# Router logits in a mixture-of-experts block: a product of the transposed x2, or 16 more columns of the mixing product

## The chip, the cores and the metric

The kernel runs on one core of a Trainium2 chip. The metric is device time in microseconds (us) of one launch, as the median of several runs; lower is better. One further execution was taken with the hardware profiler, and every row quoted below comes from it.

## What is computed

The input is x of shape (32, 256, 128) in float32: 32 batch elements of 256 tokens, 128 features each. Cut to what matters here:

```python
x = layernorm(x + attention(x))                  # causal, 8 heads, low-rank keys and values
n1 = layernorm(x) * g1 + be1
x2 = x + n1 + (n1 @ mix_w + mix_b)
flat = layernorm(x2) * g2 + be2                  # tokens x 128
probs = softmax(flat @ router_w)                 # tokens x 8 experts
topw, topi = top_k(probs, 2)
y = sum over the two experts of topw * (silu(flat @ w1[e] + b1[e]) @ w2[e] + b2[e])
out = layernorm(x + x2 + y)                      # x being the first layernorm's result
```

The router's logits are `flat @ router_w`: one row of 8 per token.

## The kernel before, in words

**Stages.** The kernel first sets up folded weights, then runs an attention stage over the 32 batch elements, and in the same loop the two layer norms, the mixing product, the router's choice and the sending of each token's row to a queue in HBM by expert. After a tail that drains this pipeline comes the expert stage (71 blocks of 256 rows), and after that a last pass with the final layer norm.

**Order of the work.** Each engine's program is written by hand. `in_fours` calls an engine's `step(b)` for b = -2 to 31; steps 12 to 27 are a hardware loop whose body holds four steps. Semaphores order the engines among each other, `wait(engine, semaphore, value)` being a wait in that engine's queue. A step b works on several batch elements at once: scores and softmax of b and b+1, the output projection of b-2, the first norm and the mixing of b-3, the second norm's statistics and the logits of b-4, and the routing of a pair of elements, half of it in an even and half of it in an odd step. The scores lie in four PSUM banks (`scores`, X in the code) that a half step fills, reads and frees again; four further banks (R) pass in the order of `RING` through all the other products. `readers` says who has to be done with a bank before TensorE may write it again.

**The path of the scores.** In each half step TensorE writes the scores (`scores`, L711 to L721), VectorE takes their row maxima (`maxes`, L1243 and L1244), VectorE and ScalarE subtract them and move the result to SBUF (`subtract`, L1253, L1255 and L1057), and only then may TensorE write the next scores. VectorE's step is: maxes and subtract of the second group, then a first stretch (second norm's statistics, `latents` L1268, routing), maxes and subtract of the first group of the next element, then a second stretch (`reciprocals` L1262, `second_norm` L1300, `first_norm` L1313, `router` L1278, first norm's statistics L1286 and L1289, routing).

**The path of the logits.** With a mean-free row c (`cen`, 128 features), the factors `rs1[:, 0]` and `rs1[:, 1]` from its variance, `m1` = g1 * (identity + mix_w) and `c1` a constant row, x1 = c * rs1[0], `x1c` = x1 + c1 and x2 = (c @ m1) * rs1[1] + x1c. GpSimd makes `cen`, `rs1`, `x1`, `x1c` and x1 + x2. TensorE transposes `cen` (L836), ScalarE copies it to `cenT`, TensorE multiplies it by `m1` (`mixed`, L846), and VectorE makes x2 from the bank (L1300). In the next step TensorE transposes x2 (L856), ScalarE copies it to `x2T` (L1067), TensorE multiplies it by `rgc`, 128 x 8, router_w with g2 folded in and its mean taken off (L799, written into the bank of the values `v`), and VectorE makes the logits, product * r2 + rb, out of that bank (L1278). r2 comes from GpSimd (L546). The tail has the same in written-out calls: `end_x2`, `end_logits`, `end_norm`.

## Time and profile before

| | us |
|---|---|
| median of 3 runs | 814.78 |
| lowest and highest run | 813.42, 815.6 |
| profiled execution, its own time | 815.32 |
| its span in the profile | 813.3 |
| busy in the span: TensorE (PE), weight loads (PEld) | 691.5 (85%), 613.6 (75%) |
| busy in the span: VectorE (DVE), ScalarE (ACT), GpSimd (POOL) | 615.6 (76%), 521.2 (64%), 483.7 (59%) |
| attention stage with its tail, expert stage, last pass | about 0 to 496, 496 to 760, 760 to 813 |

The profile names an instruction by its line in the kernel (L1243), its engine and what it writes and reads (out<-in). An engine works its queue in order. "Idle before <-X" is how long the engine stood before an instruction and whose end released it; "issue" is idle time for which the profile shows no releaser. Busy time counts instructions only, and small dependent instructions leave short gaps between them, so the starts of instructions tell more than the busy share. The time of one launch is the span plus some 2 us around it.

### The profile page before, as it was taken

The page shows a single profiled execution, that of the slowest core. Times are in us where ns is not written, and L with a number is a line of the kernel's source. Part 1 is how long each engine was busy: PE and PEld are TensorE (multiplying, and loading weights), DVE is VectorE, ACT ScalarE, POOL GpSimd, SP SyncE. Part 2 cuts the span into 40 slices and gives each one's busy share as a digit, 9 for nine tenths or more (in the row PEclk, how much of TensorE's full clock was granted, in tenths as well). Part 3 has the DMA queues.
Part 4 walks back from the last instruction along what each step waited for, and adds up shares of the span by engine and source line. Part 5 has one row for each costly group of instructions (what it writes and reads, how often), then busy time and mean ns, then how long its engine had stood idle before and what let it go on. Part 6 is the DMA issues. An engine that isn't in the chain of part 4 may idle for free.

```text
span 813.3 us, 28678 instructions
## 1 busy us (share of the span) xinstructions
PE 691.5 (85%) x8227; PEld 613.6 (75%) x8228; DVE 615.6 (76%) x2179; ACT 521.2 (64%) x1289; POOL 483.7 (59%) x700
## 2 busy tenths in 40 slices
PE   6799999999999999999996734999999999998000
PEld 5677888878887878787885733999999999998000
DVE  2546699889989989899987756677777777766685
ACT  2567777777777777777775132666666666664155
POOL 3004357777777777777777663455555555556475
PEclk9899999999999999999999555999999999999555
DMA  3014343522212121222212113222222222221585
GB/s 83 21 30 119 82 117 96 143 60 64 76 55 70 48 77 48 70 58 66 70 49 60 51 35 113 69 73 77 70 79 77 76 75 70 66 78 45 180 267 174
DMA packets 78075, 65.84 MB, mean 81 GB/s; under 512 B 20020, under 2 KB 64543, under 8 KB 78009
## 3 DMA queue, kind: packets, MB, share of 16 engines
q1 hardware_dynamic: 69368, 47.95, 21.9%
q0 software_dynamic: 8640, 17.06, 6.4%
q8 instruction: 34, 0.56, 0.3%
q14 instruction: 33, 0.26, 0.1%
HBM read 41.04 MB, written 24.84 MB: 81 GB/s over the span
## 4 chain that ended last, share of the span: by engine, by line
PE 49%; issue 15%; DVE 14%; POOL 13%; DMA 3%; ACT 2%; SPq 1%; DVEq 1%; POOLq 1%; ACTq 0%
PE bank L1015 16%; PE scores L1003 4%; PE scores L1004 4%; PE bank L736 4%; PE scores L1005 4%; POOL queue_scratch L528 4%; PE bank L751 2%; DVE negm L1244 2%; POOL r L647 2%; PE bank L991 2%; PE scores L711 2%; PE bank L755 2%; PE bank L777 2%; PE bank L787 2%; ACT diff L1057 1%
## 5 line engine op out<-in xcount | busy, mean ns | idle before, releaser
L631 POOL DMA_INDIRECT y_scratch<-yb,dest x142 | 137.9, 971 | 119.9 <-DVE gate_b L1624 94.8
L1171 ACT ACTIVATE hT<-scores,b_cur 128x256 f32<-128x256 f32 x284 | 111.3, 474 | 75.1 <-PE scores L1005 74.1
L1047 ACT ACTIVATE probsT<-bank 128x512 f32<-128x512 f32 x192 | 113.3, 609 | 44.5 <-PE bank L736 44.5
L1015 PE MATMUL bank<-w_sb,hT 128*128 x1136 | 138.3, 275 | 0.0
L1015 PEld LDWEIGHTS bank<-w_sb,hT 128*128 128x128 f32 x1136 | 132.3, 192 | 0.0
L736 PE MATMUL bank<-ident,diff 128*128 128x128 f32 x768 | 117.4, 283 | 2.1 <-ACT ys L1073 1.3
L1243 DVE TENSOR_REDUCE negm<-scores 128x4 f32<-128x1024 f32 x64 | 78.3, 1223 | 31.6 <-PE scores L721 30.1
L736 PEld LDWEIGHTS bank<-ident,diff 128*128 128x128 f32 x768 | 84.1, 142 | 21.4 <-issue 13.4
L1057 ACT ACTIVATE diff<-scores,negm 128x256 f32<-128x256 f32 (+1 forms) x256 | 86.9, 433 | 6.6 <-DVE negm L1244 6.5
L1003 PE MATMUL scores<-zT_hi,w_cur 128*128 128x256 f32 x284 | 86.7, 305 | 0.0
L528 POOL DMA_INDIRECT queue_scratch<-rows_all,slots x64 | 65.3, 1020 | 26.5 <-issue 20.4
L1004 PE MATMUL scores<-zT_lo,w_cur 128*128 128x256 f32 x284 | 80.8, 284 | 0.0
L1005 PE MATMUL scores<-zT_hi,w_cur 128*128 128x256 f32 x284 | 80.4, 283 | 0.0
L528 POOL DMA_INDIRECT queue_scratch<-stage,slots x64 | 64.8, 1012 | 24.7 <-issue 15.7
L1630 DVE CAST w_cur<-w_sb 128x512 fp32r x71 | 32.4, 457 | 51.0 <-issue 31.6
L751 PE MATMUL bank<-probsT,v_sb 128*32 128x256 f32 (+1 forms) x1024 | 66.6, 332 | 0.6 <-DVE logits L1278 0.4
L561 POOL TENSOR_TENSOR cen<-a_sb,mv 128x256 f32<-128x256 f32 x29 | 18.2, 628 | 81.8 <-DVE mv L1289 81.2
L755 PE MATMUL bank<-probsT,ones_col 128*32 128x256 f32 (+1 forms) x1024 | 65.0, 326 | 0.0
L1073 ACT COPY ys<-bank 128x512 f32<-128x512 f32 x64 | 38.6, 603 | 28.5 <-PE bank L755 28.5
L711 PE MATMUL scores<-k_sb,q_sb 32*128 32x256 f32 x512 | 45.7, 424 | 12.8 <-ACT diff L1057 10.6
L1004 PEld LDWEIGHTS scores<-zT_lo,w_cur 128*128 128x128 f32 x284 | 55.0, 194 | 0.0
L1003 PEld LDWEIGHTS scores<-zT_hi,w_cur 128*128 128x128 f32 x284 | 54.7, 193 | 0.4 <-ACT w_cur L1180 0.4
(226 smaller groups left out, 1699.0 us busy)
## 6 DMA issues: line engine op xcount, KB each, us to landing
xb<-queue_scratch SPq DMA_DIRECT2D x71, 132.0 KB, 2.1
rec_bc<-recips_scratch SPq DMA_DIRECT2D x128, 64.0 KB
yv<-y_scratch SPq DMA_DIRECT2D x32, 256.0 KB, 3.1
xq<-in_L_attn_x SPq DMA_DIRECT2D x32, 128.0 KB, 2.4
xr<-in_L_attn_x SPq DMA_DIRECT2D x32, 128.0 KB, 2.4
w_sb<-in_L_ffn_w SPq DMA_DIRECT2D x16, 256.0 KB
out<-o_sb SPq DMA_DIRECT2D x16, 256.0 KB, 2.5
y_scratch<-yb,dest POOLq DMA_INDIRECT x142
```

The costliest lines, as they stand in the source:

```text
L528: pool.indirect_dma_start(out=queue_d, out_offset=bass.IndirectOffsetOnAxis(ap=slots[:, q.parity, k, t:t + 1], axis=0), in_=row, in_offset ...
L631: pool.indirect_dma_start(out=y_d, out_offset=bass.IndirectOffsetOnAxis(ap=dest[:, p, m:m + 1], axis=0), in_=yb[:, p, m, :], in_offset=Non ...
L736: ins = tr(o[:, r * P:(r + 1) * P], diff[:, g, r, at:at + P], ident[:])
L751: mm(o[LAT * r:LAT * (r + 1), at:T], v_sb[:, p, n, g, :], pt, start=first, stop=not first, skip_group_check=True)
L755: ins = mm(o[LAT * r:LAT * (r + 1), T + at:2 * T], ones_col[:], pt, start=False, stop=not first, skip_group_check=True)
L1003: mm(o, hi, zT_hi[:, p], start=True, stop=False)
L1004: mm(o, hi, zT_lo[:, p], start=False, stop=False)
L1005: ins = mm(o, lo, zT_hi[:, p], start=False, stop=True)
L1015: ins = mm(bank[4 + p][:, m * P:(m + 1) * P], hT[:, p, f, m * P:(m + 1) * P], w2_sb[:, bass.ds(e, 1), f, :].rearrange("p e d -> p (e d)"), ...
L1047: nc.scalar.activation(probsT[:, g, f].rearrange("p r k -> p (r k)"), ring(f"f{f}", g, c)[:], ACT.Exp).then_inc(exp_done, 1)
L1057: ins = nc.scalar.activation(diff[:, g, r, at:at + n], X[:, r, at:at + n], ACT.Identity, bias=negm[:, g, t, r:r + 1])
L1171: nc.scalar.activation(hT[:, p, f, :], bank[2 * p + f // 2][:, (f % 2) * BLOCK:(f % 2 + 1) * BLOCK], ACT.Silu, bias=b1_cur[:, p, f:f + 1]) ...
```

## The change

The mixing product gets 16 columns more. `m1` becomes the first 128 columns of `m1x`, 128 x 144; the next 8 hold `rgc`, the last 8 hold `m1 @ rgc` (`m1r`). `c1r` = c1 @ rgc is a constant. All are set up once, in steps 0 and 1: two transposes and two small products on TensorE, one copy on ScalarE, two on VectorE. Since x2 @ rgc = (c @ m1 @ rgc) * rs1[1] + (c @ rgc) * rs1[0] + c1 @ rgc, VectorE now makes `pre` from the mixing bank with two small instructions for each of the two token tiles (`half_logits` ahead of x2, `all_logits` behind it), and the logits later from `pre` in SBUF (`finish_logits`). The transposes of x2, ScalarE's copy to `x2T` and the products with `rgc` go, in the loop and in the tail, with their semaphores; `pre_dve` is new. The bank of the mixing product is free when `pre` is done, no longer when x2 is; the bank of the values no longer waits for the logits; GpSimd's `rs1` waits for the `pre` of the element before.

```diff
-        m1 = sb("m1", [P, P])
+        WIDE = P + 2 * EXPERTS
+        m1x = sb("m1x", [P, WIDE])
+        m1, rgc, m1r = m1x[:, 0:P], m1x[:, P:P + EXPERTS], m1x[:, P + EXPERTS:]
+        c1r = sb("c1r", [P, EXPERTS])
...
-        x2T = sb("x2T", [P, T], part=attention)
+        pre0 = sb("pre0", [P, QT, EXPERTS], part=attention)
+        pre = sb("pre", [P, 2, QT, EXPERTS], part=attention)
...
-        RING = ("f0 k q f1 pv f2 x2t ct", "f0 f1 pv f2 v m1 wvo xt")
+        RING = ("f0 k q f1 pv f2 free ct", "f0 f1 pv f2 v m1 wvo xt")
...
-                "v": (v_read, 1, 1, 1), "m1": (b_dve, -3, B_DVE, 2), "xt": (xt_read, 2, 1, 1),
+                "v": (v_read, 1, 1, 1), "m1": (pre_dve, -3, 2 * QT, 2 * QT), "xt": (xt_read, 2, 1, 1),
...
-            if name == "v":
-                found.append((lg_read, b.shift(-4), 1, 1))
...
                 wait(pool, a_pool, c.n(A_POOL, 3))
+                if c.shift(-1).exists():
+                    wait(pool, pre_dve, c.n(2 * QT))
...
-                if old.exists():
-                    wait(pe, x2t_read, old.n(1, 1))
-                    for t in range(QT):
-                        at = 2 * GROUPS * LAT + t * EXPERTS
-                        ins = mm(o[:, at:at + EXPERTS], x2T[:, t * P:(t + 1) * P], rgc[:], start=True, stop=True)
-                    ins.then_inc(lg_done, 1)
...
-                    ins = mm(o[:, t * P:(t + 1) * P], cenT[:, t * P:(t + 1) * P], m1[:], start=True, stop=True)
+                    ins = mm(o[:, t * WIDE:(t + 1) * WIDE], cenT[:, t * P:(t + 1) * P], m1x[:], start=True, stop=True)
...
-            def x2_to_columns(c, b):
...
-                d = b.shift(-4)
-                move(d, x2t_read, b, "x2t", 0, x2T[:], x2t_done, lg_done, d.n(1))
...
             def router(c, b):
                 if c.exists():
-                    if b.shift(1).exists():
-                        wait(dve, v_read, b.shift(1).n(1, 1))
-                    wait(dve, lg_done, c.n(1, 1))
+                    wait(dve, pre_dve, c.n(2 * QT, 2 * QT))
                     wait(dve, b_pool, c.n(B_POOL, 3))
...
+                    finish_logits(c)
+
+            def finish_logits(c):
+                for t in range(QT):
+                    ins = v.scalar_tensor_tensor(logits[:, c.parity, t], pre[:, c.parity, t], r2[:, t:t + 1], rb[:],
+                                                 ALU.mult, ALU.add)
+                ins.then_inc(lg_read, 1)
+
+            def half_logits(c, o):
+                for t in range(QT):
+                    at = t * WIDE + P + EXPERTS
+                    v.scalar_tensor_tensor(pre0[:, t], o[:, at:at + EXPERTS], rs1[:, 1, t:t + 1], c1r[:],
+                                           ALU.mult, ALU.add).then_inc(pre_dve, 1)
+
+            def all_logits(c, o):
+                wait(dve, pre_dve, c.n(2 * QT, QT))
+                wait(dve, lg_read, c.n(1, -1))
+                for t in range(QT):
+                    at = t * WIDE + P
+                    v.scalar_tensor_tensor(pre[:, c.parity, t], o[:, at:at + EXPERTS], rs1[:, 0, t:t + 1], pre0[:, t],
+                                           ALU.mult, ALU.add).then_inc(pre_dve, 1)
...
                     o = ring("m1", 1, b)
+                    half_logits(c, o)
                     for t in range(QT):
...
+                    all_logits(c, o)
```

VectorE, second stretch of a step, between the subtraction of the scores and the first norm's statistics; before:

```order
L1255 TENSOR_TENSOR diff<-scores,negm 128x2x128
L1262 RECIPROCAL recips<-sums 128x16
L1300 SCALAR_TENSOR_TENSOR x<-bank,rs,x1c 128x128 x2
L1313 TENSOR_TENSOR a_sb<-bank,xr 128x256
L1278 SCALAR_TENSOR_TENSOR logits<-bank,r,rb 128x8 x2
L1286 BN_STATS st<-a_sb 128x6 x2
L1289 BN_AGGR mv<-st 128x2 x2
```

and now:

```order
L1220 TENSOR_TENSOR diff<-scores,negm 128x2x128
L1227 RECIPROCAL recips<-sums 128x16
L1250 SCALAR_TENSOR_TENSOR pre<-bank,rs,c1r 128x8 x2
L1280 SCALAR_TENSOR_TENSOR x<-bank,rs,x1c 128x128 x2
L1258 SCALAR_TENSOR_TENSOR pre<-bank,rs,pre 128x8 x2
L1294 TENSOR_TENSOR a_sb<-bank,xr 128x256
L1243 SCALAR_TENSOR_TENSOR logits<-pre,r,rb 128x8 x2
L1265 BN_STATS st<-a_sb 128x6 x2
L1268 BN_AGGR mv<-st 128x2 x2
```

Four instructions of 128x8 stand around x2's two, and the two of the logits read `pre` in SBUF in place of the bank.

TensorE, the end of a step's first half and the places behind it (REGISTER_ALU is the sequencer's work for a wait); before:

```order
L736 MATMUL bank<-ident,diff 128x128 x4
L856 MATMUL bank<-ident,x 128x128 x2
L59 REGISTER_ALU x2
L836 MATMUL bank<-ident,cen 128x128 x2
...
L799 MATMUL bank<-rgc,x2T 128x8 x2
L803 MATMUL bank<-wkv_sb,xT 128x64 x2
L59 REGISTER_ALU
L846 MATMUL bank<-m,cenT 128x128 x2
```

and now:

```order
L741 MATMUL bank<-ident,diff 128x128 x4
L59 REGISTER_ALU x2
L834 MATMUL bank<-ident,cen 128x128 x2
...
L801 MATMUL bank<-wkv_sb,xT 128x64 x2
L59 REGISTER_ALU
L844 MATMUL bank<-m1x,cenT 128x144 x2
```

Two transposes and two products of 8 columns are gone from each step, and the mixing products are 144 columns wide.

## Rows read from the trace of the kernel before

**Rows 1.** Busy by stretch: us, busy (x) of PE, PEld, DVE, ACT, POOL; clock, DMA share, GB/s

```profile
115.11:430.46 315.35, 308.48 (x4493) 254.34 (x4495) 283.65 (x877) 239.06 (x589) 238.27 (x371) 1.00 0.27 72
```

**Rows 2.** Waits, 190 to 430 us, VectorE and TensorE: us in total, times, longest

```profile
DVE ylT L1268 <- DMA rec_bc<-recips_scratch: 0.7, 2, 0.4
DVE a_sb L1313 <- PE bank L825: 0.3, 1, 0.3
...
PE scores L711 <- ACT diff L1057: 3.9, 9, 0.6
```

**Rows 3.** VectorE in order of time: start, duration; the maxima that open steps 7 and 31

```profile
115.11 1.22 DVE L1243 TENSOR_REDUCE negm<-scores 128x4 f32<-128x1024 f32 x1
...
430.46 1.22 DVE L1243 TENSOR_REDUCE negm<-scores 128x4 f32<-128x1024 f32 x1
```

**Rows 4.** VectorE in order of time, second stretch of one even step

```profile
296.83 0.24 DVE L1262 RECIPROCAL recips<-sums 128x16 f32<-128x16 f32 x1
296.99 0.52 DVE L1300 SCALAR_TENSOR_TENSOR x<-bank,rs,x1c 128x128 f32<-128x128 f32 x2
297.42 0.41 DVE L1313 TENSOR_TENSOR a_sb<-bank,xr 128x256 f32<-128x256 f32 x1
297.75 0.35 DVE L1278 SCALAR_TENSOR_TENSOR logits<-bank,r,rb 128x8 f32<-128x8 f32 x2
298.02 0.48 DVE L1286 BATCH_NORM_STATS2 st<-a_sb 128x6 f32<-128x128 f32 x2
298.65 0.25 DVE L1289 BATCH_NORM_AGGREGATE mv<-st 128x2 f32<-128x6 f32 x2 [0.16 <-issue]
```

**Rows 5.** VectorE in the tail: two small instructions that read SBUF alone

```profile
458.07 0.16 DVE L1493 TENSOR_SCALAR ve<-mv 128x2 f32<-128x2 f32 x1
458.13 0.16 DVE L1494 TENSOR_SCALAR ve<-mv 128x2 f32<-128x2 f32 x1
```

**Rows 6.** TensorE's weight loads in order of time, an odd step

```profile
302.94 0.25 PEld L856 LDWEIGHTS bank<-ident,x 128*128 128x128 f32 x2
303.16 0.25 PEld L836 LDWEIGHTS bank<-ident,cen 128*128 128x128 f32 x2
...
307.41 0.53 PEld L799 LDWEIGHTS bank<-rgc,x2T 128*128 128x128 f32 x4
307.85 0.53 PEld L803 LDWEIGHTS bank<-wkv_sb,xT 128*128 128x128 f32 x4
308.30 0.53 PEld L846 LDWEIGHTS bank<-m,cenT 128*128 128x128 f32 x4
```

**Rows 7.** TensorE and VectorE in order of time: last part of the scores, their maxima

```profile
298.03 0.32 PE L721 MATMUL scores<-chunk_bf,mask_bf 32*128 32x64 bf16 x16
...
299.53 1.23 DVE L1243 TENSOR_REDUCE negm<-scores 128x4 f32<-128x1024 f32 x1
```

**Rows 8.** GpSimd and VectorE in order of time, around one overlap

```profile
290.94 0.72 POOL L575 TENSOR_TENSOR x1c<-x,c 128x256 f32<-128x256 f32 x1 [0.18 <-POOL x L572]
...
291.09 0.63 DVE L1347 TENSOR_TENSOR equal<-gate,top_w 128x32 f32<-128x32 f32 x1
```

**Rows 9.** VectorE by line and form, 190 to 430 us: count, busy, mean ns, idle

```profile
L1347 DVE TENSOR_TENSOR equal<-gate,top_w 128x32 f32<-128x32 f32 x9 | 5.8, 642 | 0.3
...
L1369 DVE TENSOR_TENSOR picked<-second_hot,place 128x32 f32<-128x32 f32 x9 | 4.6, 515 | 0.3
L1367 DVE TENSOR_TENSOR picked<-first_hot,place 128x32 f32<-128x32 f32 x9 | 4.2, 469 | 0.3
...
L1352 DVE SCALAR_TENSOR_TENSOR gate<-first_hot,gate 128x32 f32<-128x32 f32 x9 | 1.7, 192 | 0.3
```

**Rows 10.** GpSimd in order of time: the centring of two elements, one pair of steps apart

```profile
300.48 0.63 POOL L561 TENSOR_TENSOR cen<-a_sb,mv 128x256 f32<-128x256 f32 x1
...
326.57 0.64 POOL L561 TENSOR_TENSOR cen<-a_sb,mv 128x256 f32<-128x256 f32 x1
```

**Rows 11.** VectorE in order of time, step 5, with the idle time before it

```profile
99.20 0.61 DVE L1300 SCALAR_TENSOR_TENSOR x<-bank,rs,x1c 128x128 f32<-128x128 f32 x2 [1.18 <-PE bank L846]
```

**Rows 12.** VectorE in the tail, with the idle time before it

```profile
478.33 0.16 DVE L1459 SCALAR_TENSOR_TENSOR nb<-mv,r 128x2 f32<-128x2 f32 x1 [3.69 <-POOL r L598]
```

More of the change, by code:

```diff
@@ L140, in build @@
         rg = sb("rg", [P, EXPERTS])
-        rgc = sb("rgc", [P, EXPERTS])
         rb = sb("rb", [P, EXPERTS])
@@ L317, in end_bank @@
         def end_bank(name):
-            return {"x2t": R[1], "ranks": R[2], "lg": R[3], "ct": bank[0], "m1": bank[1], "wvo": bank[2],
+            return {"ranks": R[2], "ct": bank[0], "m1": bank[1], "wvo": bank[2],
                     "fold": bank[3]}[name]
@@ L868, in fold_b1 @@
                     ins.then_inc(fold_pe, 1)
-            def end_x2(k):
-                o = end_bank("x2t")
-                wait(pe, x2t_read, LAST[k].n(1))
-                if k == 0:
-                    wait(pe, b_dve, LAST[0].n(B_DVE, 2))
-                else:
-                    wait(pe, end_dve, at_end("x2", k))
-                for t in range(QT):
-                    ins = tr(o[:, t * P:(t + 1) * P], x2[:, LAST[k].parity, t], ident[:])
-                ins.then_inc(x2t_done, 1)
-            def end_logits(k):
-                o = end_bank("lg")
-                wait(pe, lg_read, LAST[k].n(1))
-                wait(pe, x2t_read, LAST[k].n(1, 1))
-                for t in range(QT):
-                    ins = mm(o[:, t * EXPERTS:(t + 1) * EXPERTS], x2T[:, t * P:(t + 1) * P], rgc[:], start=True, stop=True)
-                ins.then_inc(lg_done, 1)
             def end_centred(k):
@@ L931, in step @@
                 fill(b, 0, 2)
-                x2_to_columns(b.shift(-4), b)
                 centred_to_columns(b.shift(-3), b)
@@ L939, in step @@
                 fill(b, 1, 2)
-                values_and_logits(b.shift(1), b.shift(-4), b)
+                value_columns(b.shift(1), b)
+                if at == 0:
+                    o = ring("m1", 1, b)
+                    ring_free(pe, "m1", 1, b)
+                    tr(o[:, 0:P], m1, ident[:])
+                    tr(o[:, P:2 * P], c1[:], ident[:]).then_inc(set_pe, 1)
+                if at == 1:
+                    o = ring("m1", 1, b)
+                    ring_free(pe, "m1", 1, b)
+                    mm(o[:, 0:EXPERTS], cenT[:, 0:P], rgc, start=True, stop=True)
+                    mm(o[:, EXPERTS:2 * EXPERTS], cenT[:, P:2 * P], rgc, start=True, stop=True).then_inc(set_pe, 1)
                 mixed(b.shift(-3), b)
@@ L1098, in step @@
                 subtract(b.shift(1), 0)
+                if isinstance(b.group, int) and b.off == 0:
+                    wait(act, set_pe, 7)
+                    cp(cenT[:], ring("m1", 1, b)[:, 0:2 * P]).then_inc(set_act, 1)
                 d = b.shift(2)
@@ L1143, in _ @@
             end_rows(0)
-            end_x2(1)
             end_rows(1)
@@ L1418, in step @@
                     setup_rest()
+                if isinstance(b.group, int) and b.off == 1:
+                    dve.wait_ge(set_pe, 8)
+                    o = ring("m1", 1, b)
+                    link(v.tensor_copy(m1r, o[:, 0:EXPERTS]))
+                    link(v.tensor_copy(c1r[:], o[:, EXPERTS:2 * EXPERTS]))
             in_fours(dve, NB, step, **LAG)
@@ L1462, in end_logits @@
                 c = LAST[k]
-                wait(dve, lg_done, c.n(1, 1))
                 wait(dve, end_pool, ROOTS.index(f"r2 {k}") + 1)
-                o = end_bank("lg")
-                for t in range(QT):
-                    ins = v.scalar_tensor_tensor(logits[:, c.parity, t], o[:, t * EXPERTS:(t + 1) * EXPERTS],
-                                                 r2[:, t:t + 1], rb[:], ALU.mult, ALU.add)
-                ins.then_inc(lg_read, 1)
+                finish_logits(c)
             def end_first(k):
@@ L1507, in end_norm @@
                 wait(dve, end_dve, at_end("x1c", k))
-                wait(dve, x2t_done, c.n(1, -1))
                 wait(dve, z2_done, c.n(1, -1))
+                wait(dve, pre_dve, c.n(2 * QT))
                 o = end_bank("m1")
+                half_logits(c, o)
                 for t in range(QT):
-                    ins = v.scalar_tensor_tensor(x2[:, c.parity, t], o[:, t * P:(t + 1) * P], rs1[:, 1, t:t + 1],
+                    ins = v.scalar_tensor_tensor(x2[:, c.parity, t], o[:, t * WIDE:t * WIDE + P], rs1[:, 1, t:t + 1],
                                                  x1c[:, t], ALU.mult, ALU.add)
                 mark("x2", k, ins)
+                all_logits(c, o)
             def end_latents(k):
```

64 lines of the change are left out of this document (20 added, 44 removed).

## The prediction, made before the changed kernel ran

> **What bounds the kernel now.** The change works in the attention stage and its tail, so I look for the wait that ends last there. First the busy times of the stretch from step 7 to step 31 [rows 1]. TensorE's 308.5 of 315.4 us suggest that it is the bound; VectorE's 283.7 look like room. Its instructions are small and many, though, with short gaps between dependent ones, so the view of waits decides. Between 190 and 430 us VectorE's longest total of waiting for anyone else is 0.7 us, for a DMA, and 0.3 us for TensorE [rows 2]; not once does it wait for scores. TensorE waits 3.9 us for ScalarE's subtraction, which itself hangs on VectorE's maxima [rows 2]. The order of time shows the same from the other side: the last scores of a half step are in the bank at 298.03 + 0.32 = 298.35 us, and VectorE begins their maxima at 299.53 [rows 7], 1.2 us late, since it is still at its own queue. TensorE is nearly full but runs ahead; **VectorE sets the pace**, and a step takes (430.46 - 115.11) / 24 = 13.14 us [rows 3].
>
> GpSimd belongs to the picture. Between 190 and 430 us the view of waits has none of it for another engine. Its centring comes 1.5 us after the means are ready (298.65 + 0.25 against 300.48) and returns after 26.09 us, two steps [rows 4, 10]. So it is full as well, at the same pace. Where its tensor instruction runs, one of VectorE's that reads two SBUF tensors takes longer: L1347 starts at 291.09 and ends at 291.72, L575 ends at 291.66 [rows 8]. The three of that kind average 642, 515 and 469 ns against 192 for one of the same shape that meets nothing [rows 9]: 0.45 + 0.32 + 0.28 = 1.05 us of each pair of steps is VectorE standing behind GpSimd.
>
> **The change part by part.**
>
> TensorE, removed: two transposes of x2, 303.16 - 302.94 = 0.22 us, and the products with rgc, 307.85 - 307.41 = 0.44 us [rows 6]. Added: 16 columns to mixing products of 128. Four instructions of 64 columns cost 0.45 us too (308.30 - 307.85), so below 128 the columns cost nothing that shows; beyond, at most in proportion, 0.45 x 16 / 128 = 0.06, at least 0. I take 0.05. TensorE loses 0.61 us a step. It lies beside VectorE's work in steps 6 to 31, where nothing of VectorE waits for it: worth nothing there.
>
> ScalarE's copy of x2T goes; ScalarE is at 239 of 315 us [rows 1] and no one on the path waits for that copy: nothing. The bank of the mixing product is freed some 0.4 us later for the keys of the next step and earlier for others; TensorE's margin of 1.2 us [rows 7] covers it, and if it did not, the keys would wait by the difference.
>
> VectorE, added: four instructions a step that read the bank, 128x8. Their price is that of the two in the trace that do the same, 298.02 - 297.75 = 0.27 us from the start of the first to the next instruction, 0.135 each [rows 4]. Four are 0.54. The two of the logits now read SBUF alone; the nearest rows are two small instructions that start 0.06 apart [rows 5], so 0.07 each would save 0.13, and if nothing is saved, 0. I take the saving, as the shape and operands are nearest. Net **+0.41 us a step**, between 0.41 and 0.54. The waits are no term of their own: `all_logits` waits for instructions with x2's 0.43 us (297.42 - 296.99) between, `finish_logits` with the 0.33 of a_sb between, against some 0.22 for one such instruction (0.35 for both less 0.135) [rows 4]; the other new waits are met a step earlier. The Trainium skill, "VectorE: DVE Perf Modes", section on the TRN2 errata, has a table with 120 fixed cycles for a PSUM source and 58 for SBUF; at 0.96 GHz that estimates 133 and 69 ns here, which agrees with both rows, and by it alone the step grows by 0.40 us.
>
> Everything behind the four in VectorE's queue shifts: x + attention (L1313), the logits, the statistics that GpSimd's centring waits for, the ranks that the bank of the queries waits for, the next maxima. Over steps 6 to 31, 26 times, that is 26 x 0.41 = **+10.7 us** if nothing gives way.
>
> What can give way is the 1.05 us per pair behind GpSimd. VectorE without it needs 26.28 - 1.05 = 25.2 us per pair, with the change 26.05, and GpSimd 26.09 [rows 10]: then both are full at the same time. VectorE comes later against GpSimd by up to the 1.5 us that the centring now lags, and the collisions shift. Ends: all collisions stay, and the price is 0.82 per pair; all go, and the price is 0. I expect collisions to stay mostly, since GpSimd's two scaling instructions fall among a dozen two-tensor instructions of the routing wherever they move, and since GpSimd itself must wait where VectorE was first: about a third of 1.05 goes, 0.32 per pair over 13 pairs, **-4.2 us**. The Trainium skill, "SBUF — State Buffer", section on who interferes with whom, says a VectorE instruction with two SBUF inputs and a GpSimd one that reads SBUF exclude each other for a whole instruction, whoever is first. Rows 8 fit that. By it the two of `finish_logits` (pre and rb, both SBUF) could also be caught, up to 0.7 us at a time; it is in the upper end below.
>
> Before step 6 VectorE waits for TensorE, for example 1.18 us for the mixing product in step 5 [rows 11]. There 0.44 us come off ahead of that product and 0.41 go on behind it, with 0.22 off ahead of the scores; with the setup's few instructions, -0.3 us, between -1.2 and +0.8.
>
> Tail: three elements pay 0.4 us each on VectorE. The last one has 3.69 us of waiting for GpSimd's root behind it [rows 12], whose queue of row sends sets the end; earlier ones are partly beside TensorE's folding. +0.2 us, between 0 and 1.5. The expert stage and the last pass are untouched.
>
> Sum: 10.7 - 4.2 - 0.3 + 0.2 = **+6.4 us** on the profiled execution's 815.3, so 821.7. The median of the runs shown is 0.5 us below that execution, so the forecast for the median is 821.
>
> **Rivals.**
>
> *Full price, or more.* The collisions stay as they are and the saving of the SBUF reads fails, or `finish_logits` meets GpSimd: 26 x 0.54 = 14 us, at worst some 0.3 us per pair more, 18. For: VectorE has no idle time at all in this stretch. Against: GpSimd gets room only up to 26.09. Time 826 to 832, chance 0.17.
>
> *GpSimd sets the pace (not slower).* VectorE's 1.05 us per pair are then how GpSimd holds it back, and added work only takes their place. Place: L1347, L1367 and L1369. Price: 13 pairs x 0 to 0.18. It decides if at least 0.65 of the 1.05 us per pair go. For: the lag of 1.5 us between the means and the centring does not grow over the pairs, so the two are tied, and GpSimd has no wait. Against: nothing but these collisions ties VectorE to it, and they depend on the moment. Time 814 to 817, chance 0.15, about a quarter of it ending at no more than 812.5 with the early gain.
>
> *TensorE is the bound after all.* It is busy 98% of the stretch. Then 28 steps x 0.61 = 17 us go and the time is 798. Against: the 1.2 us for which scores lie finished. Chance 0.05.
>
> *It doesn't do what it says.* The lists of instructions show both removals and the wide product, so I give this no chance.
>
> **Numbers.** The forecast, 817.5 to 826 around 821, has 0.63; full price 0.17, GpSimd 0.15, TensorE 0.05. The range of 8 in 10 takes in the forecast's own bounds, most of the full price and most of GpSimd's case: 813.5 to 829.5. A measurement of this kernel can tell about 0.3%, 2.4 us, from no change. Slower by more than that (above 817.2) are forecast and full price less a small part of the forecast: 0.77. Faster by more (below 812.4): TensorE's case and a bit of GpSimd's: 0.08. Within: 0.15.
>
> **What would show it.** Right: the step in steady state grows from 13.14 to about 13.4 us; `half_logits` and `all_logits` take 0.135 us from start to start and the logits 0.07; VectorE still has no waits for scores; TensorE's waits for ScalarE's subtraction or for the bank of the queries grow from 3.9 us to above 10 us; GpSimd begins to wait for VectorE's means before its centring; the three colliding instructions drop below 642, 515 and 469 ns by a third. Wrong: a step of 13.1 us with those three near 192 ns (GpSimd's case), a step of 12.6 with VectorE idle before its maxima (TensorE's), or the three unchanged with a step above 13.5 (full price).

## The result, and the profile after

The changed kernel takes 829.7 us (829.5 to 830.1, 4 runs) against 814.1 (812.5 to 815.6, 4 runs): ratio 1.0197, interval 1.0175 to 1.0219. It is slower, as forecast, but 8.7 us above the 821 and just outside the range, whose top was 829.5. The profiled execution took 829.5, with a span of 827.4.

First the stretch of [rows 1] (windows; the same columns, PEclk is the granted clock):

```profile
114.88:445.56 330.68, 300.22 (x4347) 242.60 (x4351) 293.27 (x974) 230.18 (x564) 240.94 (x372) 0.98 0.25 69
```

Steps 7 to 31 take 330.68 us against 315.35, +15.3. Before them 0.2 us are gained (114.88 against 115.11), behind them 1.0 (827.40 - 445.56 = 381.84, before 813.3 - 430.46 = 382.84). TensorE is busy 8.3 us less, ScalarE 8.9 less, VectorE 9.6 more. The granted TensorE clock is 0.98 of full instead of 1.00; VectorE waits for TensorE only 0.5 us in all in this stretch, so this isn't what makes the difference.

Second, the waits between 190 and 430 us, the rows that count here, against [rows 2]:

```profile
engine line waited for: us in total, times, longest us
...
PE scores L716 <- ACT diff L1031: 22.2, 19, 3.0
ACT diff L1031 <- DVE negm L1209: 18.8, 10, 3.0
...
DVE negm L1208 <- issue: 9.2, 3, 3.1
POOL cen L565 <- DVE mv L1268: 8.3, 3, 2.8
...
DVE diff L1218 <- DVE negm L1209: 1.9, 4, 0.5
```

Read from the end of the chain: TensorE waits for ScalarE's subtraction, that for VectorE's maxima, GpSimd for VectorE's means, and VectorE for nobody else: "issue" is time in which nothing that the profile shows holds it. It stands three times, 3 us each. In order of time (start, duration, idle before):

```profile
237.76 1.23 DVE L1208 TENSOR_REDUCE negm<-scores 128x4 f32<-128x1024 f32 x1 [3.14 <-issue]
...
294.62 1.23 DVE L1208 TENSOR_REDUCE negm<-scores 128x4 f32<-128x1024 f32 x1 [3.02 <-issue]
...
351.54 1.22 DVE L1208 TENSOR_REDUCE negm<-scores 128x4 f32<-128x1024 f32 x1 [3.05 <-issue]
```

The distance is four steps: these are the three jumps back of the hardware loop that `in_fours` makes of steps 12 to 27. The kernel before stands there too, for 0.44, 0.38 and 0.38 us. A queue that moves instructions is at work while it stands. Its packets, MB and share, first from 291 to 296 us, around the second stand, then from 235 to 390 us:

```profile
q14 instruction: 2, 0.02, 1.0%
```

```profile
q14 instruction: 14, 0.11, 0.3%
```

In the kernel before, the same queue moves nothing from 235 to 390 us; over the whole execution it carries 47 packets now and 33 before. 9.21 - 1.20 = **8.0 us** of the 15.3 are these stands. Four short waits at L1218, one in each round of the loop, are 1.9 us more that the kernel before doesn't have. The rest of the 7.3 is spread over the steps. The small instructions, in order of time (x2 stands for two):

```profile
345.66 0.27 DVE L1250 SCALAR_TENSOR_TENSOR pre<-bank,rs,c1r 128x8 f32<-128x8 f32 x2
345.84 0.60 DVE L1280 SCALAR_TENSOR_TENSOR x<-bank,rs,x1c 128x128 f32<-128x128 f32 x2
346.36 0.35 DVE L1258 SCALAR_TENSOR_TENSOR pre<-bank,rs,pre 128x8 f32<-128x8 f32 x2
346.62 0.41 DVE L1294 TENSOR_TENSOR a_sb<-bank,xr 128x256 f32<-128x256 f32 x1
346.95 0.35 DVE L1243 SCALAR_TENSOR_TENSOR logits<-pre,r,rb 128x8 f32<-128x8 f32 x2
347.22 0.48 DVE L1265 BATCH_NORM_STATS2 st<-a_sb 128x6 f32<-128x128 f32 x2
```

`all_logits` takes 346.62 - 346.36 = 0.26 us for two, as forecast; `half_logits` and x2 together take 346.36 - 345.66 = 0.70, which is the 0.43 of x2 alone before and 0.27 for two; the logits, which read SBUF alone now, still take 347.22 - 346.95 = 0.27, the 0.27 of [rows 4], not 0.13. What the added work meets shows in VectorE's groups (190 to 430 us: busy, mean ns), beside [rows 9]:

```profile
L1233 DVE TENSOR_TENSOR ylT<-rec_bc,ys 128x512 f32<-128x512 f32 x17 | 14.2, 832 | 0.1
...
L1347 DVE COPY counts<-totals 128x8 f32<-128x8 f32 x9 | 6.0, 671 | 0.0
...
L1350 DVE TENSOR_TENSOR picked<-second_hot,place 128x32 f32<-128x32 f32 x9 | 2.1, 237 | 0.3
...
L1348 DVE TENSOR_TENSOR picked<-first_hot,place 128x32 f32<-128x32 f32 x9 | 1.7, 193 | 0.3
...
L1328 DVE TENSOR_TENSOR equal<-gate,top_w 128x32 f32<-128x32 f32 x8 | 1.5, 192 | 0.3
```

The three that GpSimd stretched in [rows 9] are at 192 (equal), 237 and 193 ns (picked), but the copy to `counts` has gone from 262 to 671 ns and ylT from 685 to 832. The collisions moved; they did not go.

### The profile page after: what moved, and what is told of

The parts are those of the page before. It is cut to its first block, busy times and chain, and to the rows that moved or that the text cites. A ratio compares the mean times of both kernels' runs of the same rounds, so it can differ in the third digit from the quotient of the medians.

```text
span 827.4 us, 28346 instructions
## 1 busy us (share of the span) xinstructions
PE 678.9 (82%) x8041; PEld 597.0 (72%) x8042; DVE 628.9 (76%) x2309; ACT 510.8 (62%) x1258; POOL 486.3 (59%) x700
## 4 chain that ended last, share of the span: by engine, by line
PE 40%; DVE 21%; issue 18%; POOL 11%; DMA 4%; ACT 3%; DVEq 1%; POOLq 1%; SPq 1%; ACTq 0%
PE bank L989 15%; PE scores L978 4%; PE scores L977 4%; PE scores L979 4%; POOL queue_scratch L530 3%; PE bank L741 2%; DVE negm L1209 2%; PE bank L965 2%; DVE st L1265 2%; PE bank L792 1%; PE scores L716 1%; ACT diff L1031 1%; PE bank L756 1%; PE bank L782 1%; POOL rs L542 1%
## 5 line engine op out<-in xcount | busy, mean ns | idle before, releaser
L530 POOL DMA_INDIRECT queue_scratch<-rows_all,slots x64 | 65.5, 1023 | 26.7 <-issue 18.2
L716 PEld LDWEIGHTS scores<-k_sb,q_sb 32*128 32x128 f32 x512 | 21.8, 188 | 45.7 <-issue 45.7
```

What stands on the lines that cost most here:

```text
L530: pool.indirect_dma_start(out=queue_d, out_offset=bass.IndirectOffsetOnAxis(ap=slots[:, q.parity, k, t:t + 1], axis=0), in_=row, in_offset ...
L716: mm(X[:, r, 0:T], q_sb[lat, p, g, P:T], k_sb[lat, p, g, :], start=True, stop=False, skip_group_check=True)
```

## The experiments

Two questions: what makes the stands, and who is paid for the 7.3 us. The measure for the second is a pair of steps in the loop, half the distance of two jumps, with the ordinary stand of some 0.38 us in it and only what a stand has beyond that taken off: 26.26 us before ((338.35 - 285.84) / 2), and with the change (351.54 - 294.62 - 3.05 + 0.38) / 2 = 27.1. Each ratio is against the kernel before as run beside it.

| run | pair, us | median, us | ratio (interval) |
|---|---|---|---|
| before | 26.26 | 813 to 815 | |
| e1 changed, other place | 27.02 | 822.3 | 1.0109 (1.0045 to 1.0172) |
| e2 before, bad place | 26.7 | 828.3 | 1.0171 (1.0110 to 1.0232) |
| e3 changed, no loop | 27.3 to 27.5 | 823.1 | 1.0107 (1.0077 to 1.0137) |
| e4 e1 + TensorE load | 27.2 | 828.1 | 1.0169 (1.0099 to 1.0239) |
| e5 before, good place | 26.27 | 820.6 | 1.0071 (1.0049 to 1.0094) |
| e6 before + four | 26.97 | 820.4 | 1.0070 (1.0037 to 1.0103) |
| e7 merged | 26.53 | 814.7 | 1.0014 (0.9994 to 1.0033) |
| e8 merged, finish on GpSimd | 28.0 to 28.2 | 838.0 | 1.0282 (1.0247 to 1.0318) |
| e9 merged, early increments | 26.5 to 27.1 | 815.1 | 0.9995 (0.9974 to 1.0017) |
| e10 before, bad place, early | 26.7 | 827.1 | 1.0131 (1.0086 to 1.0176) |
| e11 e9 + ScalarE move | 26.31 | 815.6 | 1.0006 (0.9985 to 1.0027) |
| e12 before + ScalarE move | 26.28 | 816.1 | 1.0015 (0.9989 to 1.0041) |
| e13 before + GpSimd wait | 26.96 | 820.6 | 1.0059 (1.0033 to 1.0086) |
| e14 e1 - GpSimd wait | 26.95 | 820.7 | 1.0073 (1.0041 to 1.0105) |
| e15 before, GpSimd shorter | 26.03 | 812.8 | 0.9970 (0.9942 to 0.9998) |
| e16 e11 + GpSimd shorter | 26.06 | 812.0 | 0.9949 (0.9928 to 0.9970) |
| e17 e9 + GpSimd shorter | 26.3 to 26.8 | 811.6 | 0.9952 (0.9928 to 0.9977) |
| e18 e12 + GpSimd shorter | 26.3 | 821.9 | 1.0085 (1.0059 to 1.0111) |

The expectations below stand as they were written. Only e1 and e9 came out at the time that their main theory gave; the others missed it, by about 1 us (e3, e6, e12, e16) up to 11 (e8). What is concluded rests on the pairs and the rows.

**The stands.** e1 puts 22 semaphore increments, which wait for nothing, at the end of each of VectorE's steps 0 to 3 of the changed kernel; e2 puts 16 there in the kernel before, e5 36.

```diff
+                if isinstance(b.group, int) and 0 <= b.off < 4:
+                    for _ in range(22):
+                        dve.sem_inc(S["apart_dve"])
```

> The changed kernel with 88 semaphore increments more on VectorE, 22 at the end of each of steps 0 to 3, ahead of the hardware loop; its loop body stays 342 instructions long and only begins 88 instructions later in VectorE's program. Theory F (instruction fetch by place): the 3.0 us that VectorE stands at each jump back of the loop (3 times) come from where the body lies in VectorE's instruction memory; moved by 88 it lies well, the idle time at the jumps falls to about 0.4 us as before the change, and the time falls by 3 x 2.6 = 8 us to about 822 (+7.5 against the kernel before). Rival S (length): the body of 342 instructions against 321 before is what is too long; then nothing changes, 829 to 831. Rival C (collisions or plain work of VectorE make the whole 15.6 us): nothing changes either.

> The kernel before with 64 semaphore increments more on VectorE, 16 at the end of each of steps 0 to 3; no other change. Theory F: its loop body of 321 instructions now lies badly, VectorE stands some 3 us at each of the 3 jumps and the time rises by about 8 us to about 822. Rival S: a body of 321 instructions is short enough wherever it lies, 814 to 815. Rival C: 814 to 815.

> The kernel before with 36 semaphore increments at the end of each of VectorE's steps 0 to 3, 144 instructions, so that its loop body lies still later than in the run with 64. Theory F (the jump back costs 3 us only where the body does not lie well in the instruction memory): this place is like that of the kernel before, the three stands before the first maxima at the loop's turns are 0.4 us again, steps 7 to 31 take 315 to 317 us, the median is 813 to 816. Rival D (the increments themselves, or the early steps that they delay, cost time, as about 6 of the 15 us of the run with 64 are not in its three stands): stands of 0.4 us, but a median of 820 or more. Rival S (every longer way to the loop makes the jump slow): stands of 3 us, 828.

In order of time, the second of the three in e1, then in e2:

```profile
287.42 1.23 DVE L1208 TENSOR_REDUCE negm<-scores 128x4 f32<-128x1024 f32 x1 [0.38 <-issue]
```

```profile
294.58 1.23 DVE L1243 TENSOR_REDUCE negm<-scores 128x4 f32<-128x1024 f32 x1 [3.13 <-issue]
```

e1: stands of 0.42, 0.38 and 0.37 us, no waits at L1218, steps 7 to 31 in 322.60, 8.1 us less than the changed kernel, and a median 7.4 less. e2: 3.19, 3.13 and 3.13 us in a kernel whose loop is as short as ever. e5, pushed further: 0.45, 0.40 and 0.40. So the place of the loop's body decides, not its length. The instruction queue carries 47 packets in the changed kernel, e2 and e10, 14 of them from 235 to 390 us; every looped kernel without stands has 32 to 34, and none in that stretch. e3, which has no loop, has 36, five of them there.
But e2 lost 14 to 15 us and not 8 (12.2 in the profiled execution), and e5 lost 7 without a stand. In e5 the increments themselves show, as idle time of 3.25 us where 36 of them stand, some 0.09 us each:

```profile
69.25 1.23 DVE L1243 TENSOR_REDUCE negm<-scores 128x4 f32<-128x1024 f32 x1 [3.25 <-issue]
```

Step 7 begins at 120.72 instead of 115.11, and from there steps 7 to 31 take 315.86, as before. That doesn't explain e2: there step 7 begins at 115.76, only 0.65 us late, and steps 7 to 31 take 326.94, +11.6, of which 8.25 are the stands. e10 keeps the increments out of the early steps and puts 64 at the start of VectorE's program.

```diff
+            for _ in range(64):
+                dve.sem_inc(S["apart_dve"])
             dve.wait_ge(const_ready, 2)
```

> The kernel before, pushed by 64 instructions to the bad place as before, but at the very start of VectorE's program: now only the jumps should cost. Theory F: three stands of 3.0 to 3.2 us, 2.75 us each more than before, +8.2 us in all; step 7 begins at 115 to 116 us, median 821 to 823. Rival D (pushing costs by something else too, as the 828.3 of the earlier run might say): 826 or more. Rival W (part of a stand is caught up): below 819.

Still 827.1, by F at least 4 us too much. Steps 7 to 31 take 327.04, +11.7: 8.55 for the stands (3.46 + 3.18 + 3.11 - 1.20), 0.36 us of "issue" ahead of other maxima in each of the four rounds of the loop, and 0.3 in a third place (top_max, 4 times, 1.3 us). e2 has the same, e1 none of them. Step 7 begins 2.3 us late. A body in a bad place thus costs more than the jump; the 2.3 us I can't explain.

e3 has no loop for these steps at all, `in_fours(dve, NB, step, before=2, after=0, first=7)`.

> The changed kernel with VectorE's 32 steps all written out (no hardware loop on VectorE in the attention stage), other engines as they are. Theories F and S: no jump, no stall, and also none of the 0.4 us: about 8 to 9 us less than the changed kernel, 821 to 822. Rival C: 829 to 830.

No stand is left, and the time is that of e1, by another way: VectorE now waits 10.2 us between 190 and 430 us for GpSimd's root of the second norm, and a pair takes longer than e1's. That it runs into GpSimd because the jumps are gone is my reading; no run shows it.

**TensorE's relief.** e4 is e1 with the transposes of `cen` and the products of the values made twice, some 0.67 us a step.

```diff
-                for t in range(QT):
+                for t in (0, 1, 0, 1):
                     ins = tr(o[:, t * P:(t + 1) * P], cen[:, t], ident[:])
```

> As e1, and TensorE does the two transposes of cen twice and the two value products twice in each step, the same results written again: about 0.22 + 0.45 = 0.67 us a step given back to TensorE, as much as the change took from it. If VectorE is the bound and TensorE's relief is worth nothing: the same as e1 within 1.5 us. If TensorE's relief was worth what it took (0.61 us a step): 32 x 0.67 = 21 us more than e1.

The median is 5.8 us above e1's, outside the 1.5 expected. In the profiled executions, 5.3 us apart, 2.05 lie before step 7 (115.31 against 113.26) and 2.95 in steps 7 to 31 (325.55 against 322.60), where a pair goes from 27.0 to 27.2. So TensorE's work isn't quite free: 1.34 us of it a pair costs 0.2. e6 goes the other way: the kernel before, all of TensorE's work kept, with four small reads of the bank on VectorE.

```diff
                     for t in range(QT):
+                        for k in range(2):
+                            v.scalar_tensor_tensor(spare8[:, 2 * t + k], o[:, t * P:t * P + EXPERTS], rs1[:, 1, t:t + 1], rb[:],
+                                                   ALU.mult, ALU.add)
```

> The kernel before, with four more small scalar_tensor_tensor of VectorE a step that read the mixing product's bank and write a spare tile (the added work of the change alone; x2 is still transposed on TensorE and the product with rgc still runs), in the 28 elements of the body before the tail, with 24 increments in each of steps 0 to 3 for the loop's place. Four cost 0.135 us each from start to start, 0.54 a step, as much as the changed kernel's net. Theory V (VectorE's added instructions alone make what is left of the loss when the stands are gone, and TensorE's relief is worth nothing): steps 7 to 31 take 321 to 325 us, median 821 to 824, within 2 us of the changed kernel in its good place (822.3). Rival T (TensorE's relief paid part of the price back): 826 or more. Rival G (GpSimd sets the pace and added work only takes the place of collisions): below 817.

A pair takes 26.97 us, e1's 27.02 within 0.05. In the loop the four instructions are the whole price, and TensorE's relief shows no worth, or 0.2 us a pair at most by e4. Outside the loop e6 can't say: its profiled execution is 4.7 us above its median, with step 7 at 118.89. Per pair the four cost 0.71 for 1.08 us of work. e7 takes two of the four away: the columns stand as m1, m1r, rgc, and x2's instruction runs over 136. GpSimd's new wait goes too.

```diff
-                        v.scalar_tensor_tensor(x2[:, c.parity, t], o[:, t * WIDE:t * WIDE + P], rs1[:, 1, t:t + 1],
-                                               x1c[:, t], ALU.mult, ALU.add).then_inc(b_dve, 1)
-                    all_logits(c, o)
+                        wide_x2(c, o, t).then_inc(b_dve, 1)
...
+            def wide_x2(c, o, t):
+                wait(dve, pre_dve, c.n(QT, t + 1))
+                return v.scalar_tensor_tensor(x2x[:, c.parity, t], o[:, t * WIDE:t * WIDE + P + EXPERTS],
+                                              rs1[:, 1, t:t + 1], x1cx[:, t], ALU.mult, ALU.add)
```

> The changed kernel in its good place, with two of the four added instructions taken away: the mixing product's columns stand as m1, m1r, rgc, the two small instructions write c1r + rs1[0] * (centred row . rgc) into eight columns more beside x1c, and x2's own instruction runs over 136 columns and gives the logits' sum too. Net against the kernel before: two small instructions, 0.27 us a step, and 16 columns more in x2's two, under 0.03. Theory V: half of the loss that is left goes, steps 7 to 31 take 318 to 320 us, median 817 to 819. Rival G (GpSimd, which needs about 26.1 us a pair, is what VectorE's work runs into, so that below some load nothing more comes back): 814 to 816. Rival C (the loss comes from where the instructions meet GpSimd's, not from their number): 821 or more.

Half the work gone, and 0.49 of the 0.76 us per pair with it, of which GpSimd's wait can be 0.07 (e14 below): 0.54 us of work cost 0.27, 1.08 cost 0.69 (e14) to 0.76. That looks like a threshold of some 0.3 us, then full price, on two loads of work. e9, the same with its increments at the start, changes nothing that can be measured.

**What the threshold is.** e8 gives the two that finish the logits to GpSimd (two tensor instructions, 128x16).

> As the merged kernel, and the two small instructions that finish the logits (times r2, plus rb) go from VectorE to GpSimd in steps 7 to 31, as two tensor instructions over 128x16 with a wait between them: VectorE has then as many small instructions a step as in the kernel before, TensorE 0.6 us less, GpSimd about 0.4 to 0.6 us more. Theory V (VectorE alone sets the pace): 812 to 815. Theory G (GpSimd needs about 26.1 us a pair itself and is a second bound right behind VectorE): it needs 27 a pair with this, steps 7 to 31 take 323 to 327 us, VectorE waits for GpSimd's roots or logits, median 821 to 827.

A pair takes 28.0 to 28.2 us, worse than the 27 forecast for a GpSimd that sets the pace, and between 244 and 404 us GpSimd's centring never waits for VectorE's means. e11 and e12 take work from VectorE instead: one head of the second subtraction goes to ScalarE.

```diff
-SUB_DVE = (2, 2)
+SUB_DVE = (2, 1)
```

> The merged kernel with its increments at the start, and one quarter of the second subtraction of each step moved from VectorE to ScalarE (two of four heads become one): VectorE has about 0.5 us a step less (half of 692 and of 415 ns less their fixed parts), ScalarE two activations of 431 ns, 0.86 us, more. Theory V (VectorE alone sets the pace): a step falls to about 12.8 us, median about 806. Theory G (GpSimd needs about 26.1 us a pair): a pair falls from 26.5 to 26.1 at most, median 809 to 812. Rival A (TensorE's scores wait for ScalarE's subtraction, which gets longer, and the bank of the scores becomes the bound): 816 or more.

> The kernel before with the same quarter of the second subtraction moved to ScalarE, its loop's place unchanged. TensorE, which has 0.6 us a step more than in the merged kernel, waits for ScalarE's subtraction already (3.9 us between 190 and 430 us). Theory G: no gain, since GpSimd needs what a pair takes now, 813 to 815. Theory V: 806 to 809. Rival A (scores late, TensorE without room to catch up): 817 or more, and worse than the merged kernel with the same move.

The starts of its instructions show 0.4 us less a step for VectorE, 0.8 a pair. Yet e12's pair stays at 26.28 and e11's only falls from the 26.53 of e7 to 26.31. "VectorE alone sets the pace" is out: below 26.3 it waits for someone (e12: 6.8 us for the mixing product in TensorE's bank, whose input GpSimd centres). e13 loads GpSimd by one wait, met long before, as the change adds one.

```diff
                 wait(pool, a_pool, c.n(A_POOL, 3))
+                wait(pool, a_pool, c.n(A_POOL, 2))
```

> The kernel before with one wait more on GpSimd a step, ahead of the first norm's root, on a value that is reached already (as the changed kernel has it, on the same place of its queue). Theory G (GpSimd sets the pace of a pair, and a met wait costs it 0.16 us, the difference of 0.34 and 0.18 before the root): a pair takes 26.26 + 0.32 = 26.6 us, steps 7 to 31 take 319 us, median 817 to 819. Theory V (VectorE's queue sets the pace): the wait is hidden, steps 7 to 31 take 315 to 316 us, median 813 to 815.

```profile
302.39 0.19 POOL L535 TENSOR_SCALAR ve<-mv 128x2 f32<-128x2 f32 x1
302.92 1.14 POOL L539 TENSOR_TENSOR rs<-ve,half_neg 128x4 f32<-128x4 f32 x1 [0.34 <-POOL ve L535]
304.40 0.61 POOL L573 TENSOR_TENSOR x<-cen,rs 128x256 f32<-128x256 f32 x1 [0.34 <-POOL rs L539]
```

GpSimd in order of time: the idle time before the root is 0.34 us, 0.18 without the wait. The pair grows by 0.70, more than the 0.32 expected for two waits. Three of GpSimd's instructions next to it have got longer (the root 1148 ns instead of 1043, the variances 259 and 284 instead of 224 and 191), 0.46 us a pair; probably they now meet others of VectorE's. VectorE waits for GpSimd's second root (4.0 us between 244 and 404 us), which it doesn't in the kernel before. Steps 7 to 31 take 321.00 us, 5.65 more, for a wait that was met long before. Does the change's own wait cost as much? e14 makes it needless.

```diff
-                if c.shift(-1).exists():
-                    wait(pool, pre_dve, c.n(2 * QT))
...
                     for t in range(QT):
+                        if t == 1:
+                            all_logits(c, o)
                         v.scalar_tensor_tensor(x2[:, c.parity, t], o[:, t * WIDE:t * WIDE + P], rs1[:, 1, t:t + 1],
```

> The changed kernel in its good place, without its new wait on GpSimd: the instructions that read rs1 stand ahead of x2's second one (half_logits, x2 of the first tile, all_logits, x2 of the second), so that the wait on x2 which GpSimd has anyway covers them; VectorE does the same work. Theory G: a pair falls from 27.0 by 0.32 to 26.7 us, steps 7 to 31 from 322.6 to about 319, median from 822.3 to about 818.5. Theory V: nothing comes back, 821 to 823, or a little more, as all_logits now waits 0.1 us for half_logits.

Hardly: the pair falls by 0.07. The two traces say why (GpSimd by line and form, 244 to 404 us: busy, mean ns, idle), first e1, then e14:

```profile
L542 POOL TENSOR_TENSOR rs<-ve,half_neg 128x4 f32<-128x4 f32 x12 | 12.5, 1043 | 3.9 <-POOL ve L537 3.9
L576 POOL TENSOR_TENSOR x<-cen,rs 128x256 f32<-128x256 f32 x12 | 10.9, 908 | 4.0 <-POOL rs L542 4.0
L579 POOL TENSOR_TENSOR x1c<-x,c 128x256 f32<-128x256 f32 x12 | 8.7, 727 | 2.1 <-POOL x L576 2.1
```

```profile
L540 POOL TENSOR_TENSOR rs<-ve,half_neg 128x4 f32<-128x4 f32 x12 | 12.5, 1044 | 2.2 <-POOL ve L537 2.2
L577 POOL TENSOR_TENSOR x1c<-x,c 128x256 f32<-128x256 f32 x12 | 11.6, 965 | 2.1 <-POOL x L574 2.1
L574 POOL TENSOR_TENSOR x<-cen,rs 128x256 f32<-128x256 f32 x12 | 7.4, 614 | 4.0 <-POOL rs L540 4.0
```

The idle time before the root falls from 3.9 to 2.2 us in 12 steps and x1 from 908 to 614 ns, but x1c rises from 727 to 965. I read it so: here VectorE is the later of the two, and GpSimd, early, stands behind it inside an instruction, where no view lists a wait. Each engine would then have its own need of a pair, and the larger would count. e15 shortens GpSimd's need: variances ahead of x1 + x2, the second variance and the negated mean behind the first root, so that one product stands behind the second root instead of two instructions, and two waits less.

```diff
+            def second_variance(old):
                 wait(pool, b_dve, old.n(B_DVE, 6))
                 pool.tensor_scalar(ve2[:], mv2[:, :, 1], EPS, None, ALU.add, ALU.bypass).then_inc(b_pool, 1)
+                pool.tensor_scalar(mr2[:], mv2[:, :, 0], -1.0, None, ALU.mult, ALU.bypass)
...
-                pool.tensor_tensor(mr2[:], mv2[:, :, 0], r2[:], ALU.mult).then_inc(b_pool, 1)
-                wait(pool, b_pool, old.n(B_POOL, 4))
-                pool.tensor_scalar(nb2[:], mr2[:], -1.0, None, ALU.mult, ALU.bypass).then_inc(b_pool, 1)
+                pool.tensor_tensor(nb2[:], mr2[:], r2[:], ALU.mult).then_inc(b_pool, 2)
...
-                    first_roots(c)
+                    first_root_of(c)
+                if old.exists():
+                    second_variance(old)
```

> The kernel before with GpSimd's step in another order and with two waits and one dependent pair less: first variances, then x1 + x2 of the older element, then the root; the second variance and the negated mean stand where GpSimd waited 0.34 us for its root; the product of both makes nb2 at once. Counted from its timeline GpSimd's step is shorter by 0.3 to 0.4 us. VectorE, TensorE and ScalarE do the same work. Theory G: a pair falls from 26.26 to what VectorE needs, which the price of added work (0.27 us for 0.54, 0.73 for 1.08) puts at some 25.9, steps 7 to 31 take 311 to 312 us, median 809 to 811. Theory V: no gain, 813 to 815. Rival C (collisions meet other instructions): anything from 811 to 818, with pairs of 26.3 and longer GpSimd instructions.

A pair takes 26.03 us, and now GpSimd waits (244 to 404 us):

```profile
POOL ve L545 <- DVE mv L1295: 6.0, 12, 0.9
```

Steps 7 to 31 take 316.3 us and not the 311 to 312 expected. The profiled execution is 3 us above the median, and in these steps VectorE waits 5.3 us for DMAs of the sums and reciprocals, against 3.9 in the kernel before; the rest of the miss I can't explain, and the gain stands on the pair and on a ratio just clear of 1. GpSimd's wait is 0.5 us a step, so I take 26.03 as VectorE's need in the kernel before and 26.26 as GpSimd's. 26.03 + 0.54 = 26.57 (e7: 26.53), + 1.08 = 27.1 (e1, e6, e14: 26.95 to 27.02). The last three take both roads.

> The merged kernel with its increments at the start, GpSimd's shorter step and the quarter of the second subtraction moved to ScalarE. GpSimd needs about 25.6 us a pair, VectorE 25.9 + 0.54 - 1.0 = 25.5, TensorE 1.2 us less than in the kernel before, where it was busy 308.5 of 315.4 us. Theory G: a pair takes 25.6 to 25.9 us, steps 7 to 31 take 307 to 311 us, median 806 to 811. Theory V: the same VectorE load gave 815.6 with GpSimd's long step, and V expects no change by GpSimd: 815. Rival A (ScalarE's subtraction, for which the scores wait, is the next bound): 812 or more with TensorE waiting over 20 us for it.

> The merged kernel with its increments at the start and GpSimd's shorter step, without the move to ScalarE. VectorE's own need of a pair, 26.03 us in the kernel before with GpSimd's shorter step, plus 0.54 for two small instructions a step: theory B (each of the two engines has its own need and the larger one counts) says 26.5 to 26.6 us a pair as with GpSimd's long step (26.53), GpSimd waiting for VectorE, median 813 to 816. Rival G (GpSimd alone): 26.0 a pair, 809 to 811.

> The kernel before with GpSimd's shorter step and the quarter of the second subtraction on ScalarE: both engines below 25.7 us a pair, TensorE with all its work (busy 308.5 of 315.4 us, 25.7 a pair). If TensorE's relief is worth something once the other two are out of the way (theory T), this one is slower than the merged kernel with the same moves (812.0): a pair of 26.2 to 26.5 us, 813 to 817, with VectorE waiting for TensorE's scores or banks. If not: 809 to 812, and the change has no part in the gain.

e16 and e17 are faster than the kernel before by 0.5%, and can't be told apart. e17's pairs take 26.8 us in one round, with 0.85 for TensorE's bank, and 26.31 in the next, 0.26 below the sum of needs: the needs add up to no better than that. Nor does the larger need alone say why e17's time is 3.5 us below e9's, when VectorE's work is the same; "the larger counts" is an approximation. e18, the same moves with x2 still transposed, is slower: VectorE waits for TensorE's product again (4.7 us between 244 and 404 us, e16 2.3). By the medians it is also 9 us slower than e15, from which it differs only by the head that ScalarE took over. So once the other two engines make room, and ScalarE does more, TensorE's relief seems to have a worth, though its size I can't give: of the 6.3 us between the spans (816.4 against e16's 810.1) 5.2 lie in steps 7 to 31 and 2.6 behind them, 1.5 go the other way before, and e18's pairs in the loop are only 0.25 us longer.

## Why the prediction was wrong

- **The step that failed: the sum has no term for VectorE's instruction stream.** "Everything behind the four in VectorE's queue shifts" was followed, the program they stand in was not. The instructions added ahead of the loop and in it moved its body to a bad place, and the three jumps back took 3.0 to 3.1 us each instead of 0.4: 8.0 us, more than the whole error against the profiled execution (829.5 - 821.7 = 7.8). No rival had it, and no rows of before pointed to it except three idle times of 0.4 us with the releaser "issue" at the jumps. With the body in a good place the same change takes 822.3 (e1), 1.3 above the forecast.
- **The steps themselves**, forecast 10.7 - 4.2 = +6.5 for 26, measured +7.3 for 24 (15.3 less the stands; e1, without them, has 322.60 - 315.35 = 7.25). The saving of 0.13 for the SBUF reads did not come: both take 0.27 us for two. The 0.06 it leant on was of another instruction, a tensor_scalar of 128x2. By that alone the term would have been 14.0. That the sum is still near is luck: one error too low, one too high. The 0.32 us per pair was right in size (1.08 - 0.76, e1), but not as "a third of the collisions": most of it is the room that VectorE had behind GpSimd's own need (26.26 against 26.03). And the kernel before waited 3.9 us in steps 7 to 31 for DMAs of the sums and reciprocals, most of it ahead of the loop, the changed one 0.9: there part of the added work cost nothing. The collisions that the term was taken from moved to other instructions (counts, ylT).
- **"VectorE sets the pace"** was half true. [rows 2] shows that it hardly waits for anyone, but by e12, e13 and e15 GpSimd had the larger need, by 0.2 us a pair, and did not show as a wait. [rows 10] couldn't decide it, as both engines come back after the same time whoever sets the pace. Nor is it so that GpSimd has no wait for another engine there; the view of the kernel before has this row, for the sending of rows:

```profile
POOL queue_scratch L528 <- DVE mv L1289: 1.8, 6, 0.3
```

  The rival on GpSimd had the right engine and the wrong price: work on VectorE is free only up to the gap of the needs. GpSimd's lag also did not turn into waits for means, except at the stands (8.3 us, three times).
- **TensorE's relief worth nothing, the waits no term:** the first held in the loop within 0.2 us a pair (e6 and e4 against e1), and seems to end where GpSimd is shortened (e18). The second held for VectorE's. GpSimd's added wait costs 0.16 us a step on its queue and was hidden only because VectorE was then later (e14); the prediction did not price it.
- **Tail and early steps:** +0.2 forecast and -1.0 measured behind step 31; -0.3 and -0.2 before step 7.
- **Range:** its top, 829.5, took in most of "full price" and no cost from outside the steps; the result, 829.7, lies beyond it. The stands alone would have moved it by 8.

## What to carry to other kernels

Where a change adds instructions to an engine with a hardware loop, look at the idle time before the first instruction of a round: it may grow from 0.4 to 3 us with the place of the body. Here 88 increments ahead of the loop brought it back in the changed kernel (e1), and 64 spoiled it in the kernel before (e2, e10); they take VectorE some 0.09 us each. An engine that waits for nobody is not thereby the bound: price a small load on each engine that is full, a wait included, and see which one the pair of steps follows. When two engines have nearly the same need, taking work from one alone brings little (e12 nothing, e15 0.2 us a pair).

## What the hardware showed that I had not expected

- A jump back took 0.37 to 0.45 us where the body lay well and 3.0 to 3.5 us where it did not, with packets on the instruction queue; in a bad place 0.36 and 0.3 us (e2, e10) or 0.48 us (the changed kernel) in the middle of each round came on top.
- A semaphore increment takes VectorE some 0.09 us (3.25 us for 36).
- A wait that is met already costs GpSimd 0.16 us (0.34 instead of 0.18 before the root).
- A scalar_tensor_tensor of 128x8 on VectorE takes 0.135 us from start to start whether its first input is in PSUM or in SBUF. The Trainium skill, "VectorE: DVE Perf Modes", section on the TRN2 errata, has 120 and 58 fixed cycles for the two; this row does not follow it.
- The wait of GpSimd for VectorE can lie inside an instruction: x1 908 ns or x1c 965 instead of 614 and 727, with no idle time in any view. That it is a wait for VectorE is inferred from the times.
